# A reordered start for the first of eight batches, with 216 extra TensorE transposes in its layer 0

### What does this kernel compute?

```python
q_logits = jnp.einsum('bnd,gd->bgn', x, w_qr)
q_top, q_idx = jax.lax.top_k(q_logits, NQ)          # NQ = 128
kv_logits = jnp.einsum('bnd,gd->bgn', x, w_kvr)
kv_top, kv_idx = jax.lax.top_k(kv_logits, NK)       # NK = 64
...
q = jnp.einsum('bgnd,ged->bgne', queries, w_q)
kv = jnp.einsum('bgnd,ged->bgne', key_values, w_kv)
k, v = jnp.split(kv, 2, axis=-1)
attn = softmax(einsum('bghid,bghjd->bghij', q, k) * DH ** (-0.5))
o = jnp.einsum('bgne,gde->bgnd', o, w_out)
...
xn = _layernorm(x)
x = x + _L0_attn_ref(xn, ...) + _L0_ffn_ref(xn, ...)
xn = _layernorm(x)
x = x + _L1_attn_ref(xn, ...) + _L1_ffn_ref(xn, ...)
```

### What does the change do?

The order of batch 0's layer 0 is no longer computed but written out in a table for each engine, FIRST. The loads of weights move from SyncE's queue to ScalarE's. Each transposed batch has a tile of its own in SBUF, batch 0's is also copied directly into xTp, and batch 0's positions are copied directly into posT. A fold stage now writes two banks, its matmuls alternating between rows 0 to 63 and rows 64 to 127. Layer 0 of batch 0 alternates between banks 6 and 5. The barrier is gone, and single waits take its place. At twelve places in TensorE's order p_spare transposes the identity into LG, which nobody reads afterwards: 216 transposes by the table.

```diff
+FIRST = {
...
+    "ACT": (
+        "p.x.0 p.x.1 p.x.2 p.x.3 p.w2 p.x.4 tanh p.x.5 p.x.6 p.x.7 lerp p.foldc.0 p.foldc.1 p.foldc.2 "
...
+    "PE": (
+        "p.x.0 p.x.1 p.log.0 p.x.2 p.log.1 p.x.3 p.log.2 dd p.x.4 p.log.3 p.x.5 p.log.4 p.x.6 p.log.5 p.x.7 "
+        "p.log.6 p.log.7 p.fold.0 p.fold.1 p.fold.2 p.fold.3 vr kw g p.nulls p.picked p.fold.4 p.fold.5 "
+        "p.spare.6 gq p.fold.6 p.fold.7 p.scan_weights gk wsum.0 small ax.0 wsum.1 s.0 ax.1 p.spare.6 s.1 ax.2 "
+        "p.spare.6 s.2 ax.3 wsum.2 s.3 p.spare.21 wsum.3 p.spare.86 ptn pt.0 vw.0 p.spare.10 o.0 pt.1 vw.1 "
+        "p.spare.10 o.1 pt.2 vw.2 yT p.spare.6 o.2 pt.3 vw.3 att p.spare.3 o.3 p.spare.2 scat p.spare.55 xT "
+        "p.spare.5 gates"),
+    "DVE": (
+        "p.ln.0 p.ln.1 lerp p.lgw p.round.0 p.round.1 p.round.2 p.round.3 p.aux p.round.4 p.round.5 p.round.6 "
+        "p.round.7 p.round.8 p.round.9 p.round.10 p.round.11 ge p.round.12 p.round.13 p.round.14 p.round.15 "
+        "p.picked selq.0 selq.1 scan.0 scan.1 gqe p.scan_weights smalle se.0 scan.2 se.1 se.2 scan.3 se.3 "
...
-        self.where = [u[2] if len(u) > 2 else n % len(banks) for _, n, u in every]
+        self.where = [u[2] if len(u) > 2 else n % (len(banks) if only is None or b == 0 else only) for b, n, u in every]
...
-        RB = Banks(bank[6:7], r_fill, {"act": r_act, "dve": r_dve}, r_units, now, B)
+        RB = Banks([bank[6], bank[5]], r_fill, {"act": r_act, "dve": r_dve}, r_units, now, B, 1)
...
-        xt_ev = ax
...
+        xt_ev = [sel[:, k * T:(k + 1) * T] for k in range(4)] + [ax[:, 0, :], ax[:, 1, :], yg[:, 4 * T:5 * T], oo[:, 1, :]]
...
-        def all_meet(eng):
-
-            eng.drain().then_inc(first_end, 1)
-            eng.wait_ge(first_end, 4)
...
+            act.wait_ge(p_ldx[1], 16 * B // 2)
+            for dst, src in loads_k:
+                act.dma_start(dst, src, allow_slow_non_contiguous=True).then_inc(p_ldk, 16)
+            for dst, src in loads_v:
+                act.dma_start(dst, src, allow_slow_non_contiguous=True).then_inc(p_ldv, 16)
+
+            def p_w2():
+                for dst, src in loads:
+                    act.dma_start(dst, src, allow_slow_non_contiguous=True).then_inc(p_ld, 16)
+                act.wait_ge(p_cst, 11)
+                for dst, src in loads2:
+                    act.dma_start(dst, src, allow_slow_non_contiguous=True).then_inc(p_ld2, 16)
+
+            def p_x(b):
                 act.wait_ge(*PB.filled(f"xT{b}"))
-                if b >= 2:
-                    act.wait_ge(p_st[b % 2], 16 * (b // 2 + (b % 2 == 0)))
-                    act.wait_ge(p_log, b - 1)
-                act.activation(xt_ev[:, b % 2, :], PB.bank(f"xT{b}")[:, :], ACT.Copy).then_inc(p_act, 1)
+                if b == 0:
+                    act.activation(xTp[:, 1:T + 1], PB.bank("xT0")[:, :], ACT.Copy)
+                act.activation(xt_ev[b], PB.bank(f"xT{b}")[:, :], ACT.Copy).then_inc(p_act, 1)
...
             def l0_vre():
+                if now[0] == 0:
+                    act.wait_ge(p_wr, 16 * B)
...
+            def p_fold(j):
+
+                if j == 0:
+                    pe.wait_ge(p_ldk, 32)
+                if j == G:
+                    pe.wait_ge(p_ldv, 32)
+                g = j % G
+                banks = [open_(PB, f"fold{2 * j + hp}") for hp in range(2)]
+                l, r = (stage["wk"], stage["wq"]) if j < G else (stage["wv"], stage["wo"])
                 for c in range(HP):
-                    mm = pe.matmul(bk[:, c * P:(c + 1) * P], l[hp, g, c, :], r[hp, g, c, :], start=True, stop=True)
-                mm.then_inc(p_fill, 1)
+                    for hp in range(2):
+                        rows = slice(hp * DH, hp * DH + DH)
+                        mm = pe.matmul(banks[hp][:, c * P:(c + 1) * P], l[rows, g, c, :], r[rows, g, c, :], start=True, stop=True)
+                        if c + 1 == HP:
+                            mm.then_inc(p_fill, 1)
...
+            def p_spare(n):
+
+                pe.wait_ge(p_pos, 3)
+                for _ in range(n):
+                    pe.transpose(LG[:, 0:P], ident[:, :], ident[:, :])
...
                 dve.wait_ge(p_posT, 1)
+                for k in range(2):
+                    last = dve.tensor_copy(posT[:, :, k, :],
+                                           LG[:, 0:NT * 64].rearrange("p (t k b g) -> p k b t g", t=NT, k=2, b=B)[:, k, 0])
+                last.then_inc(p_pos, 1)
...
             def l0_selq(half):
-                dve.wait_ge(ld_posT, at(ld_posT) + 16)
+                if now[0] > 0:
+                    dve.wait_ge(ld_posT, at(ld_posT))
+                else:
+                    dve.wait_ge(p_pos, 2)
+                    dve.wait_ge(p_st, 16 * (B + 1))
```

More of the change, by code:

```diff
@@ L66 @@
 }
+FIRST = {
+    "SP": (
+        "p.st.0 p.st.1 p.st.2 p.st.3 p.st.4 p.st.5 p.st.6 p.st.7 p.xn0 vre kwe p.picked wsum.0 wsum.1 wsum.3"),
+    "ACT": (
[4 rows of a table added]
+    "POOL": (
[8 rows of a table added]
+    "DVE": (
[5 rows of a table added]
+}
 A_KNOTS = ((0.0, 2.5), (0.438, 56.0), (0.458, 60.0), (1.0, 106.0))
@@ L80, with __init__ @@
 A_LAG, Z_LAG, F_LAG = (D_LAG + 5, D_LAG + 6, D_LAG + 7), D_LAG + 8, D_LAG + 10
-N_LOADS, N_LOADS_M, N_LOADS_2 = 18, 5, 5
+N_LOADS, N_LOADS_M, N_LOADS_2 = 14, 5, 5
 class Banks:
-    def __init__(self, banks, filled, freed, units, now, batches=1):
+    def __init__(self, banks, filled, freed, units, now, batches=1, only=None):
         every = [(b, n, u) for b in range(batches) for n, u in enumerate(units)]
@@ L224, in body_stages, with first_stages @@
     return out
[L227 to L250, removed]
+def first_stages(eng):
+    out = []
+    for name in FIRST[eng].split():
+        own, *k = name.split(".")
+        layer = "l0"
+        if own == "p":
+            layer, own, k = "p", k[0], k[1:]
+        out.append((layer, 0, own) + tuple(int(v) for v in k))
+    return out
 def layers(nc, x, ddw, mixes, projw, gnw, gnb, qkr, wqn, wkn, wvn, won, nkT, nvT, null_token,
@@ L371, in layers @@
         bank = [ctx.enter_context(nc.psum_tensor(f"bank{k}", [P, 512], F32)) for k in range(8)]
-        first_end = sem("first_end")
         out_sent = sem("out_sent")
@@ L394, in layers @@
         p_top = ssem("p_top"); p_pos = ssem("p_pos"); p_posT = ssem("p_posT"); p_zero = ssem("p_zero")
-        p_blk = ssem("p_blk"); p_log = ssem("p_log"); p_st = [ssem(f"p_st{s}") for s in range(2)]
-        p_ld2 = ssem("p_ld2"); p_ldm = ssem("p_ldm"); ld_xT = ssem("ld_xT")
+        p_blk = ssem("p_blk"); p_log_ = ssem("p_log"); p_st = ssem("p_st"); p_ldk = ssem("p_ldk"); p_ldv = ssem("p_ldv")
+        p_ld2 = ssem("p_ld2"); p_ldm = ssem("p_ldm")
         ld_x = ssem("ld_x", 16); ld_xn = ssem("ld_xn", 16); next_xT = ssem("next_xT", 16)
@@ L505, in layers @@
         xb = rb[:, :, :, :].rearrange("p a b c -> p (a b c)")
-        xt_ev = ax
-        wr_pad = lp[:, :, :].rearrange("p a b -> p (a b)")[:, 0:B * 64].rearrange("p (b n) -> p b n", b=B)
+        xt_ev = [sel[:, k * T:(k + 1) * T] for k in range(4)] + [ax[:, 0, :], ax[:, 1, :], yg[:, 4 * T:5 * T], oo[:, 1, :]]
+        wr_pad = beat[:, 0:B * 64].rearrange("p (b n) -> p b n", b=B)
         lgw, msk, onesr = (pt[0:64, k, :, :].rearrange("p a b -> p (a b)") for k in range(3))
@@ L569, in run @@
                     f(*s[3:])
-        FIRST = first_stages()
         @block.sync
@@ L581, in _, with p_st_ @@
                              x[b].rearrange("(t p) d -> p t d", p=P)).then_inc(p_ldx[b * 2 // B], 16)
[L582 to L585, removed]
             loads_m = [(ddw_s[:, :], ddw), (mix_s[:, :], mixes), (projw_s[:, :, :], projw[:, 0:5, :]),
                        (oww_s[:, :], projw[:, 5, :]), (null_s[:, :], null_token.partition_broadcast(P))]
-            loads2 = [(wsi_s, wcat), (wqkv_s[:, :, :, :], wqkv), (wsd_s[:, :], wsd), (wor_s[:, 0:2, :], wor[0:2].rearrange("c p m -> p c m")),
-                     (wor_s[0:DH, 2, :], wor[2, 0:DH])]
             for dst, src in loads_m:
                 sp.dma_start(dst, src, allow_slow_non_contiguous=True).then_inc(p_ldm, 16)
[L592 to L596, removed]
+            assert len(loads_m) == N_LOADS_M
+            def p_st_(b):
                 src, k = (xa, b) if b < 4 else (xb, b - 4)
@@ L600, in _, with p_xn0 @@
                 sp.wait_ge(p_act, PB.was_read(f"xT{b}")[1])
-                sp.dma_start(xT_d[b], xt_ev[:, b % 2, :]).then_inc(p_st[b % 2], 16)
+                sp.dma_start(xT_d[b], xt_ev[b]).then_inc(p_st, 16)
                 if b == 0:
[L604 to L612, removed]
+                    sp.dma_start(xT_d[B], xt_ev[0]).then_inc(p_st, 16)
+            def p_xn0():
+                sp.wait_ge(p_wr, 16 * B)
+                sp.wait_ge(p_st, 16 * (B + 1))
+                sp.dma_start(xn[:, :, :].rearrange("p t d -> p (t d)"), xn_d[0]).then_inc(ld_xn, 16)
+                l0_loadx()
             def p_picked():
@@ L616, in p_picked @@
```

(129 more changed lines are left out.)

5 lines of the change are left out of this document (removed), and 6 rows, old and new, of the table FIRST.

### What did one profiled run look like?

The page is one execution under the profiler, slowest core; times in us unless marked ns, Lnnn a source line. Parts: engine busy times, 40 slices in busy tenths (PEclk is TensorE's granted clock), DMA queues, the critical chain, the costliest instruction groups (busy, mean ns, idle before and its releaser), DMA issues.

```text
span 1629.6 us, 24245 instructions
## 1 busy us (share of the span) xinstructions
PE 1482.4 (91%) x9074; PEld 973.3 (60%) x9074; DVE 1066.0 (65%) x1946; ACT 557.5 (34%) x1229; POOL 913.4 (56%) x599
## 2 busy tenths in 40 slices
PE   4696599998999999998999999998999989998997
PEld 2464456675657745675657745675657745675566
DVE  6725467747785677747785678657685678648642
ACT  1211021463126421463126421553036421551064
POOL 0213056675675565675675566674676475673635
PEclk9565699999999999999999999999999999999998
DMA  8611031101210031102210032003110032000000
GB/s 285 197 26 52 1 85 43 43 1 45 66 26 34 1 84 47 40 1 58 53 27 34 7 78 52 34 1 83 27 27 34 8 78 52 27 2 7 1 1 8
DMA packets 36068, 72.38 MB, mean 44 GB/s; under 512 B 6017, under 2 KB 19538, under 8 KB 34290
## 3 DMA queue, kind: packets, MB, share of 16 engines
q1 hardware_dynamic: 35954, 70.84, 15.2%
HBM read 59.88 MB, written 10.94 MB: 43 GB/s over the span
## 4 chain that ended last, share of the span: by engine, by line
PE 75%; DVE 11%; POOL 7%; ACT 3%; issue 3%; SPq 1%; DMA 1%; DVEq 0%; ACTq 0%; POOLq 0%
PE bank L1231 18%; PE bank L1277 8%; PE bank L1292 7%; PE bank L1269 7%; PE bank L1130 4%; PE bank L1245 3%; PE bank L1103 3%; PE bank L1188 2%; PE bank L1137 2%; PE bank L1179 2%; PE bank L1080 2%; PE bank L1197 2%; POOL vv L791 2%; PE bank L1148 2%; POOL sel L751 2%
## 5 line engine op out<-in xcount | busy, mean ns | idle before, releaser
L1231 PE MATMUL bank<-wqkv_s,x2T 128*128 128x512 f32 x960 | 467.8, 605 | 8.5 <-DVE oo L1707 5.0
L1707 DVE TENSOR_TENSOR yg<-bank,sg 128x512 f32<-128x512 f32 x336 | 220.1, 682 | 91.2 <-PE bank L1245 53.9
L1727 DVE TENSOR_REDUCE nmax<-bank 128x1 f32<-128x512 f32 x256 | 168.1, 680 | 165.7 <-PE bank L1269 165.0
L1231 PEld LDWEIGHTS bank<-wqkv_s,x2T 128*128 128x128 f32 x960 | 169.0, 194 | 149.6 <-issue 121.4
L559 POOL TENSOR_TENSOR yg<-oo,wins 128x1280 f32<-128x1280 f32 x56 | 140.0, 2517 | 152.2 <-DVE oo L1736 152.2
L864 ACT ACTIVATE pt<-bank 128x512 f32<-128x512 f32 x256 | 153.1, 598 | 155.9 <-PE bank L1277 155.9
L971 ACT ACTIVATE pr<-bank,nmax 128x512 f32<-128x512 f32 x256 | 175.2, 684 | 20.2 <-DVE nmax L1727 20.0
L1277 PE MATMUL bank<-ident,pr 128*128 128x128 f32 x1024 | 165.4, 284 | 4.2 <-ACT pr L971 4.2
L791 POOL TENSOR_TENSOR vv<-vv,yg 128x512 f32<-128x512 f32 x88 | 117.1, 1331 | 82.9 <-DVE yg L1707 75.6
L1269 PE MATMUL bank<-kT,qT 64*128 64x256 f32 x1024 | 145.2, 402 | 9.9 <-DVE yg L1707 8.9
L1277 PEld LDWEIGHTS bank<-ident,pr 128*128 128x128 f32 x1024 | 109.0, 141 | 73.8 <-issue 49.4
(11 more groups left out here) (243 smaller groups left out, 2374.6 us busy)
## 6 DMA issues: line engine op xcount, KB each, us to landing
vb<-v_scratch SPq DMA_DIRECT2D x32, 512.0 KB, 4.5
rb<-r_scratch SPq DMA_DIRECT2D x32, 512.0 KB, 6.5
rb<-pos_scratch SPq DMA_DIRECT2D x8, 1024.0 KB, 4.6
wqkv_s<-in_wqkv_dram SPq DMA_DIRECT2D x1, 3840.0 KB, 11.8
xT_scratch<-ax SPq DMA_DIRECT2D x9, 256.0 KB, 2.0
xTp<-xT_scratch SPq DMA_DIRECT2D x9, 256.0 KB, 9.8
v_scratch<-vb SPq DMA_DIRECT2D x8, 256.0 KB, 2.0
r_scratch<-rb SPq DMA_DIRECT2D x8, 256.0 KB, 2.0
```

Of the source, the lines that this page charges most:

```text
L1231: pe.matmul(bk[:, :], x2T[:, t * P:(t + 1) * P], wqkv_s[:, kind, e, :], start=True, stop=True)\
L1707: dve.tensor_tensor(gated(c).rearrange("p (h d) -> p h d", h=H), YB.bank(f"y{c}")[:, :].rearrange("p (h d) -> p h d", h=H), g5[:, t, 1 if ...
L1727: dve.tensor_reduce(nmax[:, a:a + 1], YB.bank(f"s{a}")[:, :], X, ALU.max, negate=True)\
```

### How long did it take before?

| | us |
|---|---|
| median of 3 executions | 1614.44 (1613.32 to 1626.05) |
| the profiled execution's own time | 1631.69 |
| its span in the profile | 1629.6 |

### What did the forecast say?

The prediction took TensorE in layer 1 as the bound from 208.7 us on, with waits and a low TensorE clock setting the pace before. Its terms, 10 + 5 + 12 + 15 + 10 - 2 = 50 us, led to 1,563 us, range 1,545 to 1,582.

### Faster or slower?

Change in run time: -3.1%.

The changed kernel takes 1577.38 us (median of 4, 1576.47 to 1582.0) against 1620.24 us for the kernel before (median of 4, 1613.32 to 1636.28). The ratio is 0.969, with a 95% interval of 0.9643 to 0.9738: it is faster by 42 to 58 us. In the two profiled executions the span falls from 1629.6 to 1574.6 us, by 55.0 us. The profiled execution of the kernel before took 1631.69 us, 11 us more than its median, so the gains read from this pair of traces are somewhat larger than the gain between the medians, which is 42.9 us.

The account below looks back on a forecast made before the run.

Parts of the forecast that it names:

- the sum of 50 us: Whole kernel: the forecast's terms added up as 10 + 5 + 12 + 15 + 10 - 2 = 50 us gained.
- layer 1 stays as it is, and only its start moves: Layer 1, from 208.7 us on: bound by TensorE, its work left alone; what counts is how much earlier batch 0's begins.
- the first picking round moves from 46.9 to about 37 us: Start of picking, batch 0: a tile for each batch ends the wait behind stores and the xTp load, saving 10 us.
- the positions no longer go over DRAM: Before the first selection at 79.5 us: the positions skip their way over DRAM, saving 5 us.
- moving the folds saves 12 us: Folds among and behind gathers and scores, 2.0 us per pair and 3.0 for the last four, move under the rounds: 12 us.
- a fuller clock saves about 15 us: TensorE steps on the chain before layer 1: a clock near full in place of half saves about 15 us.
- the second bank and the barrier's removal save some 10 us: Before layer 1 of batch 0: the second bank and the missing barrier together save some 10 us.
- the transposes delay other work by 2 us: Spare transposes on TensorE: 24 us in all, but in waits about as long, so charged at 2 us.
- more activity makes the chip grant less clock in layer 1: Layer 1: 5% less clock over 1,420 us costs 71 us, time near 1,635 us; slower by over 1% had chance 0.02.

### Why was the prediction right or wrong?

The main cause: layer 0 of the first batch, which nothing hides, takes 82.6 us from the end of the picking (the choice of tokens on VectorE) to the gates of layer 1 instead of 126.2. That is 43.6 of the 55.0 us between the two profiled executions. TensorE did its steps there at a granted clock of 0.57 to 0.65, with its other work and the copies out of its one PSUM bank in between; in the changed kernel it does them at 0.89 to 1.00, with two banks and the folds moved away. Undone one at a time in the changed kernel, the second bank cost 10.6 us of this way, the moved folds 9.5 and the extra transposes 6.6; all three undone together cost 20.9. The other half of the 43.6 us came with the rest of the change and is not separated by a run.

What the clock alone is worth shows in the old order: extra transposes alone, put into it, brought 31.6 us (1635.27 to 1603.64 us; 29.6 by the ratio, with an interval of 23 to 36), 20.0 of them between the picking and the gates,, and the score loop's clock from 0.57 to 0.85. In the changed kernel the transposes are not what raises the clock of the score loop (the stretch of the score matmuls): without them it was 0.89 as with them. The time was then 1586.89 us (ratio to the kernel before 0.9713, against 0.9667 and 0.969 with them; the intervals overlap), and the trace lost 6.6 us, most of it in the output loop (the value and output matmuls), which took 23.1 us instead of 16.8. The profile's busy share does not tell the two clocks apart: in the score loop TensorE was busy for 93% of the time at a clock of 0.57 before, and for 90% at 0.89 in the new order without the transposes.

The forecast was 1563 us, with 1577.38 us measured, and its sum was a gain of 50 us. The gain is 42.9 us by the medians of the first comparison (1620.24 to 1577.38) and 53.0 us by those of a later one (1631.86 to 1578.83). The forecast started from 1614.44, the median of three executions of the kernel before; a fourth raised the median to 1620.24, so 5.8 of the 14.4 us of miss lie in the start. From 1614.44 the sum of 50 us gives 1564.4; the 1563 us are 1.4 lower than that. Point by point:

- That layer 1 stays as it is, and only its start moves: right. It takes 1413.4 us against 1420.0 in the profiled pair, but in a second trace of the changed kernel 1421.1, so this difference is within what one kernel shows.
- That the first picking round moves from 46.9 to about 37 us, for 10 us: wrong. This step failed. The row at 46.9 us was where the chain of waits joined VectorE's work, not the first round. VectorE's timeline of the kernel before shows rounds from 39.64 us:

```profile
38.92 0.68 DVE L1398 COPY pt<-bank 64x512 f32<-64x512 f32 x1 [8.04 <-PE bank L1001]
39.64 0.69 DVE L1403 MAX8 hmax<-pt 64x8 f32<-64x512 f32 x1
...
44.89 0.69 DVE L1433 SCALAR_TENSOR_TENSOR th<-th,dif 128x512 f32<-128x512 f32 x1 [0.78 <-ACT th L870]
...
46.83 0.68 DVE L1403 MAX8 hmax<-pt 64x8 f32<-64x512 f32 x1
```

- In the changed kernel the first round is at 41.04 us, 1.4 later. ScalarE, which now issues the loads of weights, does so from 22.26 to 32.70 us between two copies of transposed batches, and stands still for them. Two lines of its timeline frame this; no run moved the loads back, so what this costs is not shown.

```profile
22.26 0.34 ACTq L842 DMA_DIRECT2D rden<-in_nkT_dram  x1
...
32.75 0.60 ACT L851 ACTIVATE ax<-bank 128x512 f32<-128x512 f32 x1 [9.90 <-issue]
```

- The Trainium skill says, in DMA: Bandwidth & Descriptors, under "Issuing engines are not separate DMA queues", that issuing from several engines saves only the sequencer's own time to issue, which is usually small relative to the DMA itself. No run here shows what the move saved on SyncE. The trace shows what it took on the new engine: ScalarE has 9.90 us between two of its own copies, filled by 19 issues.
- That the positions no longer go over DRAM, for 5 us: right in size, with 6.2 us measured from the end of the picking to the gather (12.2 to 6.0), but the way over DRAM was not what ended last. In the kernel before the load of the positions was issued at 74.45 us and landed 2.6 us later, near 77.0, and the selection started at 79.53. VectorE stood for 6.81 us behind a copy of ScalarE, and ScalarE for 10.44 us behind the null weights, which TensorE computed at a clock of 0.50:

```profile
78.21 0.20 ACT L849 ACTIVATE u_s<-bank 128x32 f32<-128x32 f32 x1 [10.44 <-PE bank L1038]
...
78.92 0.69 DVE L1448 SCALAR_TENSOR_TENSOR dif<-dif,bank 128x512 f32<-128x512 f32 x1 [6.81 <-ACT dif L898]
79.53 2.35 DVE L1454 TENSOR_TENSOR sel<-iota,posT 128x1024 f32<-128x1024 f32 x2
```

- The new order also puts the null weights before the end of the picking, so the two are not separated. Only 3.4 us, the 0.95 of the picking among them, reach the first score matmul (94.09 to 90.65 us), since folds now stand before it on TensorE.
- That moving the folds saves 12 us: nearly right in size. Put back into the score loop, with the null and scan weights, they cost 9.5 us by the trace and 2 to 6 by the ratios. The forecast took the 2.0 us for a pair of units and the 3.0 us for four; they are one unit and two, and the sum of the rows is as it says. The forecast put them "under the rounds"; they went around the gather, where they hold the first score matmul back.
- That a fuller clock saves about 15 us: the mechanism was right, as the old order with extra transposes shows: they took 20.0 us from the way between the picking and the gates (126.2 to 106.2). In the new order they are worth only 6.6; what the rest of the higher clock is worth there was not measured by itself.
- That the second bank and the barrier's removal save some 10 us: too small. One bank cost 10.6 us, and the stretch that holds the barrier is 3.9 us shorter (13.6 to 9.7), so together some 14 us. No run put the barrier back, so its part is read from the stretch alone.
- That the transposes delay other work by 2 us: too high where it was looked at. In the first group of the output loop they fill 1.24 us of a wait that is 1.04 us long without them, 0.2 us more; the score loop lasts 16.1 us with them and 16.2 without.
- That more activity makes the chip grant less clock in layer 1, the way to 1635 us: did not happen. From 600 to 800 us the clock is 0.99 against 0.98 before, and over the whole kernel 0.979 against 0.945.

So a term of 10 us that did not exist was made up for by terms that the forecast had too small: the sum of 50 us was near, but not each of its steps. That the errors nearly cancel is luck.

What stays open is the part of 32.9 us (1631.86 to 1598.96 us) that is left with no transposes, one bank and the folds in the loop. The traces place it: 7.0 us before the score loop (24.3 to 17.3 us from the end of the picking), 9.3 in it, 3.8 in the softmax stage, 3.9 behind the gates, 5.5 in layer 1. In the score loop the folds are the same matmuls, but now in pairs on the two halves of the rows; that these are what keeps its clock at 0.86 instead of 0.57 was not tested. In the kernel before the clock fell from 1.00 (86 to 94 us) to 0.50 (96 to 102 us) while TensorE's records show it busy almost throughout (7.47 of 8 us and 6.00 of 6 us), right after a series of matmuls of 9 columns and of 1. The changed kernel has the same series and falls too (0.50 from 92 to 94 us), but is back at 1.00 by 96 us; the kernel before was back only from 102 to 106 us (0.93) and then stayed at 0.50 until 127.

### What carries over to other kernels?

Where one batch's work lies bare, look at the granted clock of that stretch before its instructions: the same four matmuls took 1.93 us in a stage at a clock of 0.63 and 1.01 us in one at 1.00. Unread work in the waits brought more in the old, looser order (20.0 us) than in the new one (6.6 us). Read a chain of waits as the path that ended last, never as the first time that a step occurs.

### What did the runs show of the hardware?

Transposes hold the clock up. From 106.8 to 121.9 us the changed kernel's TensorE did little else than its 107 extra transposes, at a clock of 1.00; without them it fell to 0.57 (107.4 to 123.0 us) and stayed at 0.63 in the next stage. The Trainium skill states in TensorE: Matmul & The Clock Gate, Part 4: PE-mode transpose, that a transpose does not count as activity for the clock in the way a matmul does. This case's traces differ: the measurement decides, and for float32 transposes of 128 x 128 they do count.

Two matmuls of 64 rows each, on the two halves of the rows, run in the time of one. At full clock 32 such instructions took 1.99 us in pairs (chain of waits of the changed kernel, 78.47 us), and 8 of one half at a time took 1.08 in the old order with extra transposes; the clock was 1.00 in both stretches:

```profile
106.09 1.08 PE bank L1038 x8
```

That is 0.062 against 0.135 us for one. The pairs also write two banks in turn; no run separates this. The Trainium skill describes this in TensorE: Matmul & The Clock Gate, Part 3: Packing small matmuls, as matmuls that run at once in separate groups of rows; by that rule, the trace agrees.

The granted clock also moves in layer 1 from execution to execution of one kernel: the changed kernel's last part, from 1400 us on, ran at 0.97 in one trace and 0.95 in another, and these executions took 1576.47 and 1588.09 us.
